# Byte sums of the second feed-forward matrix: two whole-matrix passes cut into eighths and spread over the quantisation

## The diff under test

T1 and T3 are each cut into eight parts of two pieces. Six parts of either are issued between the steps of quantising pieces 7 to 12, the last two of either right after piece 15; T3 is made directly behind T1, and its signal is now the second of the four. T2 and T4 stay whole. The staging place that lay where T1 is written (`p2_5`) is gone, so pieces 8 to 15 rotate through three places (0, 3, 4) where there were four. TensorE waits for the first three sums before its third product; it waited for two there, and for the third before its fifth.

```diff
-W2_SLOT = [0, 1, 2, 0, 1, 0, 0, 0, 3, 4, 5, 0, 3, 4, 5, 0]
+W2_SLOT = [0, 1, 2, 0, 1, 0, 0, 0, 3, 4, 0, 3, 4, 0, 3, 4]
...
-                    elif p in (8, 9, 10):
+                    elif p in (8, 9):
                         sy.wait_ge(s_p3, NG)
...
-                dv.wait_ge(s_gelu, NF + 4 * NG)
-                for p in range(N_IN_QUADS, NP):
-                    quant2_above(p)
-                    quant2_below(p)
...
+                def t1_part(j):
+                    return b_sum(bs3[0], w2h[:, 0, 1, :, :], w2h[:, 0, 0, :, :], ALU.subtract, j,
+                                 NP // 2)
+                def t3_part(j):
+                    return b_sum(w2h[:, 0, 1, :, :], w2h[:, 1, 1, :, :], w2h[:, 0, 1, :, :],
+                                 ALU.subtract, j, NP // 2)
+                dv.wait_ge(s_p3, NG)
+                dv.wait_ge(s_gelu, NF + 4 * NG)
+                for p in range(N_IN_QUADS, NP):
+                    j = p - N_IN_QUADS
+                    quant2_above(p)
+                    if 2 * j + 1 < p:
+                        t1_part(j)
+                    quant2_below(p)
+                    dv.drain()
+                    if 2 * j + 1 < p:
+                        t3_part(j)
+                for j in range(N_IN_QUADS - 1, NP // 2):
+                    inst = t1_part(j)
+                inst.then_inc(s_bs, 1)
+                dv.drain()
+                for j in range(N_IN_QUADS - 1, NP // 2):
+                    inst = t3_part(j)
+                inst.then_inc(s_bs, 1)
...
-                dv.drain()
-                dv.wait_ge(s_p3, NG)
-                b_sum(bs3[0], w2h[:, 0, 1, :, :], w2h[:, 0, 0, :, :], ALU.subtract, 0,
-                      1).then_inc(s_bs, 1)
...
-                b_sum(bs3[1], w2h[:, 1, 1, :, :], bs3[0], ALU.subtract, 0, 1).then_inc(s_bs, 1)
-                b_sum(w2h[:, 0, 1, :, :], w2h[:, 1, 1, :, :], w2h[:, 0, 1, :, :], ALU.subtract,
-                      0, 1).then_inc(s_bs, 1)
+                b_sum(bs3[1], w2h[:, 1, 1, :, :], bs3[0], ALU.subtract).then_inc(s_bs, 1)
...
                     product(bank["d"], a_sum[0], halves_of(bs[0], 512))
                     if q == 0:
-                        te.wait_ge(s_bs, 2)
+                        te.wait_ge(s_bs, 3)
...
                     product(bank["a"], h_half(t1, 1), w2h[:, 1, 0, :, :], onto=True)
-                    if q == 0:
-                        te.wait_ge(s_bs, 3)
```

More of the change, by code:

```diff
@@ L174, in build_nc @@
           at("p2_2", 2048, F32, a_H1 + 24576), at("p2_3", 2048, F32, a_R),
-          at("p2_4", 2048, F32, a_XT + 8192), at("p2_5", 2048, F32, a_XT + 16384)]
+          at("p2_4", 2048, F32, a_XT + 8192)]
     sgq = [at(f"sgq{i}", 2048, I8, a_W2Q + 16384 + 2048 * i) for i in range(2)]
@@ L355, in build_nc @@
         d_ws = [sem(f"d_ws{i}") for i in range(6)]
-        d_p2 = [sem(f"d_p2_{i}") for i in range(6)]
+        d_p2 = [sem(f"d_p2_{i}") for i in range(5)]
         d_yw = [sem(f"d_yw{i}") for i in range(2)]
@@ L1127, in _, with b_sum @@
                         quant2_below(QUANT_AT_QUAD[g])
-                dv.wait_ge(s_gelu, NF + 4 * NG)
-                for p in range(N_IN_QUADS, NP):
-                    quant2_above(p)
-                    quant2_below(p)
-                def b_sum(dst, in0, in1, op, part, parts):
+                def b_sum(dst, in0, in1, op, part=0, parts=1):
                     c = 16 // parts
@@ L1224, in _ @@
                 a_sum_3(0)
-                b_sum(bs3[1], w2h[:, 1, 1, :, :], bs3[0], ALU.subtract, 0, 1).then_inc(s_bs, 1)
-                b_sum(w2h[:, 0, 1, :, :], w2h[:, 1, 1, :, :], w2h[:, 0, 1, :, :], ALU.subtract,
-                      0, 1).then_inc(s_bs, 1)
+                b_sum(bs3[1], w2h[:, 1, 1, :, :], bs3[0], ALU.subtract).then_inc(s_bs, 1)
                 dv.wait_ge(s_mm1, 2 * NF)
                 a_sum_4(0)
-                b_sum(bs3[2], w2h[:, 1, 0, :, :], bs3[1], ALU.subtract, 0, 1).then_inc(s_bs, 1)
+                b_sum(bs3[2], w2h[:, 1, 0, :, :], bs3[1], ALU.subtract).then_inc(s_bs, 1)
                 for q in range(NQ):
```

## What the kernel has to compute

```python
xn = layernorm(x)                               # x: 8 x 2048 x 1024
ssm = scan(layernorm(xn)*gamma + beta)          # 64 states a channel
a = xn + ssm @ W_out.T + b_out
w_t = clip(round(w / mean(abs(w))), -1, 1)      # ternary W1 and W2
h = gelu(xn @ ternary(W1).T + b1)               # 1024 -> 4096
f = h @ ternary(W2).T + b2                      # 4096 -> 1024
out = x + a + f
```

## The kernel as it stood

| | us |
|---|---|
| measured, median of three | 563.86 (561.91 to 646.47) |
| profiled execution | 562.62 |
| its span on the slowest core | 561.0 |
| TensorE busy (matmul) | 535.9 |
| VectorE busy | 391.1 |
| ScalarE busy | 293.5 |

### Its profile

The page is one execution under the profiler, slowest core; times in us unless marked ns, Lnnn a source line. Parts: engine busy times, 40 slices in busy tenths (PEclk is TensorE's granted clock), DMA queues, the critical chain, the costliest instruction groups (busy, mean ns, idle before and its releaser), DMA issues.

```text
span 561.0 us, 9397 instructions; the slowest of 8 cores (556.9 to 561.0 us)
## 1 busy us (share of the span) xinstructions
PE 535.9 (96%) x3228; PEld 270.1 (48%) x3228; DVE 391.1 (70%) x565; ACT 293.5 (52%) x357; POOL 109.3 (19%) x115
## 2 busy tenths in 40 slices
PE   4788999999999999999999999989999999999997
PEld 0376766677444444444344444433444444444443
DVE  5688888875699965659986559998456383554733
ACT  3668899998635889877777785312110202011000
POOL 7000000000100097678670000011101001010000
PEclk9889999999999999999999999998999999999999
DMA  7979998949879997722224962058745547364411
GB/s 204 190 233 326 309 310 281 314 148 337 284 232 327 385 321 279 227 76 81 99 99 151 311 237 76 0 149 206 167 137 92 162 100 182 113 118 151 75 76 75
DMA packets 21918, 107.17 MB, mean 191 GB/s; under 512 B 3014, under 2 KB 3014, under 8 KB 14576
## 3 DMA queue, kind: packets, MB, share of 16 engines
q1 hardware_dynamic: 15844, 86.79, 47.7%
q0 software_dynamic: 5728, 19.69, 15.7%
q10 hardware_dynamic: 300, 0.09, 0.1%
HBM read 92.19 MB, written 16.78 MB: 194 GB/s over the span
## 4 chain that ended last, share of the span: by engine, by line
PE 76%; DVE 8%; DVEq 6%; ACT 5%; issue 3%; DMA 1%; SPq 0%; ACTq 0%
PE pX L1467 10%; PE pY L1467 9%; PE pW L1304 7%; PE pW L1467 7%; PE pQ L1467 6%; PE pY L1280 5%; PE pQ L1404 4%; PE pX L1404 4%; PE pW L1404 4%; PE pY L1404 4%; PE pY L1418 3%; PE pX L1418 3%; DVE bs L1137 3%; PE pQ L1418 2%; PE pW L1418 2%
## 5 line engine op out<-in xcount | busy, mean ns | idle before, releaser
L632 POOL DMA_DIRECT2D xr<-scr_yw x16 | 13.7, 854 | 213.0 <-ACT xr L852 213.0
L1304 PE MATMUL pW<-woT,yT 128*128 128x512 bf16 x240 | 54.2, 379 | 0.3 <-ACT yws L724 0.3
L962 DVE TENSOR_TENSOR u<-xn,gm 128x1024 bf16<-128x1024 f16 x80 | 49.5, 686 | 0.3 <-issue 0.2
L1280 PE MATMUL pY<-PP,u 128*128 128x128 bf16 x640 | 40.3, 225 | 0.9 <-ACT yT L717 0.9
L852 ACT ACTIVATE xr<-xr,sb,sa 128x1024 f32<-128x1024 f32 x16 | 19.9, 1244 | 38.8 <-DMA xr<-x 38.8
L1280 PEld LDWEIGHTS pY<-PP,u 128*128 128x128 bf16 x640 | 37.9, 101 | 1.2 <-issue 0.9
L1304 PEld LDWEIGHTS pW<-woT,yT 128*128 128x128 bf16 x240 | 22.7, 98 | 25.4 <-issue 0.5
L846 ACT ACTIVATE fold<-pW 128x512 f32<-128x512 f32 x4 | 2.4, 598 | 61.6 <-PE pW L1467 61.6
L589 POOL DMA_DIRECT2D scr_yw<-yws x16 | 9.3, 580 | 129.3 <-ACT yws L724 129.3
L846 ACT ACTIVATE fold<-pQ 128x512 f32<-128x512 f32 x4 | 2.4, 598 | 52.4 <-PE pQ L1467 52.4
L1404 PE MATMUL pQ<-xT,w1q 128*128 128x512 f16 x128 | 28.9, 379 | 0.6 <-DVE w1q L1044 0.6
(11 more groups left out here) (219 smaller groups left out, 1139.7 us busy)
## 6 DMA issues: line engine op xcount, KB each, us to landing
p<-w SPq DMA_DIRECT2D x16, 1024.0 KB, 9.4
g<-w SPq DMA_DIRECT2D x15, 1024.0 KB, 9.3
kr<-w SPq DMA_DIRECT2D x14, 1024.0 KB, 12.8
gx<-x SPq DMA_DIRECT2D x16, 512.0 KB, 7.1
scr_yw<-yws POOLq DMA_DIRECT2D x16, 512.0 KB, 8.1
xr<-x SPq DMA_DIRECT2D x16, 512.0 KB, 4.3
xr<-scr_yw POOLq DMA_DIRECT2D x16, 512.0 KB, 6.0
out<-xr SPq DMA_DIRECT2D x15, 512.0 KB, 3.4
```

The lines of the kernel that those rows point to most:

```text
L632: gp.dma_start(xr[i][:, :], scr_yw.ap()[e * 128:(e + 1) * 128, :], accum_op=ALU.add).then_inc(d_acc[i], 16)
L962: dv.tensor_tensor(u[c % 2][k][:, :], xn[c % 4][:, :], gm[k][:, :], ALU.mult)
L1280: te.matmul(pY[:, bs], u[c % 2][k][:, bs], PP[c % 2][:, k * 128:(k + 1) * 128], start=(k == 0 and b == 4 * hb), stop=False)
L1304: inst = te.matmul(pO[i][:, hf * 512:(hf + 1) * 512], yT[i % 2][:, b * 128:(b + 1) * 128], woT[:, q:q + 512], start=(b == 0), stop=(b == 7))
```

## Timing with the edit

Run time went down by 0.57%.

| | before | changed |
|---|---|---|
| median, us | 563.06 (22 runs) | 559.56 (22 runs) |
| ratio to before, 95% interval | | 0.9943 [0.9928, 0.9957] |
| span of the profiled slowest core, us | 561.0 (core 1) | 556.9 (core 7) |
| TensorE busy, us | 535.9 | 533.3 |
| VectorE busy, us | 391.1 | 392.7 |

The change made the kernel 0.57% faster, 3.2 us of 563, with 0.43 to 0.72% inside the interval. A few executions, up to 646 us, were disturbed in either kernel; the ratio leaves them out, so it isn't the quotient of the two medians.

The account below looks back on a forecast made before the run. TensorE sets the time from block 3's start to the end; 562.6 us profiled less 4.6 for the sixth product's wait and aftermath, plus 0.5 for a brief stall in block 3, gives 558.5 us, range 556.0 to 562.5.

Parts of the forecast that it names:

- The wait and its aftermath: Last stage, first round: the sixth product's 2.96 us wait for the fold and its 1.68 us slowdown go, together 4.64 us.
- Where T2, T4 and the fold end: VectorE before the sixth product: T2 ends near 361 us and T4 near 371, 5 us before that product.
- The cost in block 3: Block 3: six pieces each cost VectorE about 4.2 us, loads start only three pieces ahead; 0.5 us added to the time.
- the last sign: End of quantising W2 in block 3: the last sign, 334.62 to 336.6 us before, comes 2 to 3 us later.
- a brief stall: Block 3: TensorE stands still briefly, for which 0.5 us was added to the time.
- TensorE's group 21: Block 3: due about 340.5 us, its bank freed by the next gelu just in time, with under 1 us to spare.
- The way to a slower end named in the forecast: Block 3: loads land in 10 us, signs come 6 us or more late, TensorE stalls repeatedly at a lowered clock: about 567 us.
- The sum: Whole kernel: 562.6 us profiled less 4.6, about 558.0, plus 0.5 for block 3, so 558.5 us.

## Looking back

### Why the prediction was right, and which of its terms was too small

**The main cause.** The last stage multiplies with W2 and needs four sums T1 to T4 over W2's bytes, made on VectorE. VectorE had one of them whole (T4, 8.69 us) in its queue ahead of the first fold of that stage, the addition by which it takes TensorE's products out of PSUM, and TensorE's sixth product waited for that fold, 1.87 to 3.49 us on the eight cores. The change takes T1 and T3, all but two of the eight parts of either, out of the queue between the last piece of W2 and the fold. T4 stays ahead of the fold but ends earlier, so the fold is ready 4.2 to 5.2 us before it is wanted, and the wait is gone on every core. Moving only T4 behind the fold, with no sum cut, measured the same ratio as the change, 0.9943; repeating T4 in the changed kernel brought the wait back on all cores (3.12 to 4.32 us) and made the time 1.0045 of that before. So the gain comes from the fold being ready in time; doing the work ahead of it earlier and putting part of that work behind it gave the same.

**The wait and its aftermath: right for the slowest core.** The forecast was that 2.96 us of wait would go, and with it 1.68 us that the sixth product lost at a granted clock of 0.67, 4.64 us together. On the slowest core of each profile the last stage went from 201.51 to 197.00 us, 4.51 us. It is not a number for every core: five of eight had no slow product before and gained 2.1 to 2.4 us. The time is that of the slowest core, and the three cores with a slow product had been the slowest, so the larger number counts. That isn't the luck of one profile. In the trace of before, the cores with a slow product had a mean granted clock of 0.988, the others 0.990 to 0.994; in each of 24 timed executions of that kernel at least one core had 0.988 or less, 114 of 192 readings of a core. In the changed kernel it was 7 of 152, with T4 behind the fold none of 56, with T4 repeated 66 of 80.

**Where T2, T4 and the fold end: the order was right, the times forecast about 2 us early.** Forecast were 361 and 371 us for the sums; T2 ended at 361.6, T4 (begun at 362.87) at 371.6, and the fold at 372.9. But block 3, the part of the hidden layer ahead of the last stage, began at 302.92 us on this core and at 304.24 on the one the forecast was read from; counted from there both sums ended about 2 us later than forecast. The fold was still 4.2 us ahead. The forecast also put T4's end at 371 "before" the fold's input at 369.85, which it is not; only the fold's end against the sixth product counted.

**The cost in block 3: the term that was mis-sized.** During block 3 pieces of W2 are loaded into staging places; ScalarE makes a piece's signs, between the gelus that free TensorE's PSUM banks, and VectorE finishes the piece, which frees its place. The change puts a part of T1 and one of T3 between VectorE's steps for each of six pieces (7 to 12), and rotates through three places instead of four. The forecast had the last sign 2 to 3 us later and allowed 0.5 us for a brief stall. Counted from the start of block 3, the last sign started at 30.4 us before (core 1) and at 35.3 after (core 7), 4.9 us later, and block 3 grew by 0.23 to 1.73 us, 1.07 in the mean. A part takes 1.22 us rather than the 1.1 of an eighth of 8.69, and with the drains between the steps the pieces 7 to 12 were finished every 4.6 us (308.40 to 331.47 us, five steps), where the forecast had 4.2; on the other cores it was 4.6 to 4.7 too. Each piece's end starts the load three pieces on, so the 0.4 us add up until the load of piece 15 starts, about 2 us in all. The chain is then: step late, load late, sign late, gelu late, bank late, TensorE stands still. The slack and the place were forecast rightly: TensorE's group 21, said to be in time by under 1 us, is where it stood still for 1.09 us, and a last sign at 33.8 us, 3.4 later than before, cost block 3 only 0.23 us (core 5). With T3 made whole again and T1's parts left, pieces came every 3.7 us (307.96 to 326.51), block 3 was back at 55.25 us on all cores and the ratio was 0.9907. The kernel before had 3.4 to 3.8 us a piece: VectorE had waited there for loads and signs, as the forecast said, and that time held one part a piece but not two. With three places and no parts block 3 was also 55.25, and the ratio 1.0016. So neither the three places nor the parts of T1 held up block 3; two parts a piece, at three places, did. How much differs between executions: with T4 repeated, which leaves block 3's code as it is, it grew by 0.3 to 4.6 us. Two parts a piece with four places weren't tried: the fourth place lay where T1 is written.

**The loads.** The way to a slower end named in the forecast, that loads through three places land in 10 us, did not come: they landed in 5.7 us at the median, against 10.2 with four places. The three places alone, without the parts, had already brought the median to 6.6 to 7.3 us on the eight cores, so fewer loads under way together is the likely reason. They were late by their start. The Trainium skill, "DMA: Bandwidth & Descriptors", section on the anatomy of one DMA, gives a fixed 2.0 us and 436 GB/s for one transfer issued from GpSimd, which would be an estimated 4.4 us for 1 MB. In the traces, on SyncE's queue, a load issued alone took 5.5 us in the kernel before, and the quickest of all 4.6.

**The sum.** The forecast was 4.64 us less 0.5 for block 3, 4.1 net. 4.51 us from the last stage less 1.73 in block 3 is 2.8 us between the two slowest cores; the timed difference is 3.2 us (0.57%, interval 0.43 to 0.72%). The forecast lay a little high, by the cost in block 3. The 1.3 us by which the two cores differ ahead of block 3 are no part of the gain: block 3 began at 302.28 to 304.24 us on the eight cores of the kernel before, and the change does nothing there.

**The clock is settled only in part.** Every slow product seen in the last stage stood behind a wait of 2.27 us or more, and in the traces without a long wait none appeared. The wait's length does not decide it alone: 3.25 us (T4 repeated) and 3.47 us (three places alone) were followed by a product at the full rate, 2.27 us (three places alone) by a slow one. The Trainium skill, "TensorE: Matmul & The Clock Gate", section "What's actually happening", has it that "the default state is throttled, and activity releases the throttle", with two levels, 1.2 and 2.4 GHz. The trace has both: on core 1 before, the granted clock was 1.00 from 379.8 us, the product's start, to 381.2, 0.50 (the lower level) from there to 384.0, and 1.00 again from 385.0, which averages to the 0.67. So the clock fell when TensorE had been at work again for 1.3 us, and rose while it worked on. What else decides whether a wait of 2.3 to 3.5 us brings the drop stays open.

### What to carry to other kernels

Before cutting work into parts to fill an engine's idle time, look at what stands in that engine's queue directly ahead of the instruction that the busy engine waits for: here moving one instruction gave what two sums cut into sixteen parts gave. Work put between the steps of a pipeline that also frees buffers costs little as long as it fits into the waiting there; what goes beyond that delays every free buffer, more with each round. Count the pace of the whole loop, with the drains and the buffers in rotation (here 3.4 to 3.8 us a piece without parts, 3.6 to 4.1 with one, 4.6 to 4.7 with two), and compare what it adds up to with the slack at the loop's end. For a time that is set by the slowest core, read the wait on every core, because an effect that strikes only some of them can be the whole difference between the slowest and the others.

### What was not expected of the hardware

- The granted clock drops on single cores, not on all, behind waits of similar length: in the kernel before on cores 0, 1 and 5 (waits of 2.81 to 3.49 us), with three staging places alone on six cores (2.27 to 4.17), with T4 made twice in the changed kernel on seven (3.12 to 4.32). A drop made the product 1.4 to 2.9 us longer than its usual 3.62.
- It can also happen inside block 3: with T4 made twice, core 1 waited 2.73 us for a gelu and its next eight matmuls took 3.31 us instead of 1.89. In the profiled execution of the changed kernel, with waits of at most 1.16 us there, no core showed that.
- Cutting a sum of 8,192 bytes a partition into eighths costs 0.13 us a part (1.22 against 8.69 / 8 = 1.09); two parts back to back took 2.36 us.
